# Row 7 of a routed-expert kernel becomes a fifth routed group, and the shared tiles of rows 2 to 7 move to the tail

**Profile.** How to read it: one execution, slowest core, us unless ns; L and a number is a source line. 1 busy time by engine, 2 the same in 40 slices (tenths; PEclk the granted TensorE clock), 3 DMA queues, 4 the chain that set the end, 5 groups by cost and what they waited for, 6 DMA issues and landing times.

```text
span 477.2 us, 13124 instructions
## 1 busy us (share of the span) xinstructions
PE 431.0 (90%) x4648; PEld 230.1 (48%) x4648; DVE 289.1 (61%) x1039; ACT 360.2 (75%) x559; POOL 244.0 (51%) x333
## 2 busy tenths in 40 slices
PE   2899898998998899999999998999998997899892
PEld 1322132432432345554454544554544477899892
DVE  6866473523734363658666476746374867658894
ACT  1688889989898687788867876778787846677660
POOL 5362450310288133222888861325888885567861
PEclk9999999999999899999999999999999999999996
DMA  6029659727313682563244874661113342334221
GB/s 171 1 86 250 143 168 309 194 78 205 52 34 128 156 166 67 161 166 86 79 128 100 218 143 129 149 163 43 58 51 80 84 106 68 102 86 109 80 74 34
DMA packets 82480, 56.12 MB, mean 118 GB/s; under 512 B 29040, under 2 KB 76784, under 8 KB 82416
## 3 DMA queue, kind: packets, MB, share of 16 engines
q1 hardware_dynamic: 78112, 47.74, 38.4%
q0 software_dynamic: 3584, 7.35, 5.5%
q10 hardware_dynamic: 720, 0.20, 0.2%
HBM read 22.62 MB, written 27.13 MB: 104 GB/s over the span
## 4 chain that ended last, share of the span: by engine, by line
PE 56%; DVE 15%; POOL 11%; issue 8%; ACT 4%; DMA 3%; SPq 1%; DVEq 0%; ACTq 0%; POOLq 0%
PE o_ps L646 16%; PE score L633 11%; POOL x_sorted L1398 4%; PE g_ps L755 3%; POOL y_back L1409 3%; PE g_ps L757 3%; PE g_ps L756 3%; PE d_ps L773 3%; DVE x_all L1228 3%; DVE hid L1185 2%; POOL hid_lo L1390 2%; PE d_ps L775 2%; PE d_ps L774 2%; ACT gate L901 1%; DMA y_back<-in_wd 1%
## 5 line engine op out<-in xcount | busy, mean ns | idle before, releaser
L880 ACT ACTIVATE attn<-score 128x1024 f32<-128x1024 f32 x256 | 256.7, 1027 | 57.5 <-PE score L633 55.9
L1390 POOL TENSOR_TENSOR hid_lo<-hid,hid_hi 128x256 f16<-128x256 f32 x119 | 81.8, 691 | 144.8 <-DVE hid_hi L1192 127.5
L646 PE MATMUL o_ps<-attn,vals 128*32 128x512 f32 x1024 | 137.3, 608 | 0.9 <-ACT o_t L887 0.7
L633 PE MATMUL score<-queries,keys 64*128 64x512 f16 x512 | 97.8, 388 | 4.3 <-ACT attn L880 3.0
L633 PEld LDWEIGHTS score<-queries,keys 64*128 64x128 f16 x512 | 24.1, 93 | 121.2 <-issue 77.4
L1185 DVE SCALAR_TENSOR_TENSOR hid<-g_ps,gate 128x256 f32<-128x256 f32 x102 | 43.2, 423 | 64.1 <-ACT gate L901 63.2
L901 ACT ACTIVATE gate<-g_ps 128x256 f32<-128x256 f32 x102 | 39.2, 384 | 14.2 <-PE g_ps L757 9.0
L755 PE MATMUL g_ps<-xt,w_hi 128*128 128x128 f16 x272 | 49.4, 220 | 0.0
L756 PE MATMUL g_ps<-xt,w_hi 128*128 128x128 f16 x272 | 49.3, 220 | 0.0
L757 PE MATMUL g_ps<-xt,w_lo 128*128 128x128 f16 x272 | 49.2, 220 | 0.0
L773 PE MATMUL d_ps<-w_hi,hid_hi 128*128 (+1 forms) x200 | 39.7, 224 | 4.4 <-DVE y_sb L1206 1.5
(11 more groups left out here) (215 smaller groups left out, 954.2 us busy)
## 6 DMA issues: line engine op xcount, KB each, us to landing
y_sorted<-y_sb SPq DMA_DIRECT2D x84, 64.0 KB
q_four<-q_parts SPq DMA_DIRECT2D x14, 256.0 KB, 2.6
queries<-q_four SPq DMA_DIRECT2D x14, 256.0 KB
k_four<-k_minus SPq DMA_DIRECT2D x14, 256.0 KB
keys<-k_four SPq DMA_DIRECT2D x14, 256.0 KB
x_sorted<-zeros SPq DMA_DIRECT2D x2, 1472.0 KB, 9.9
queries<-q_three SPq DMA_DIRECT2D x14, 192.0 KB
keys<-k_three SPq DMA_DIRECT2D x14, 192.0 KB
```

Of the source, the lines that this page charges most:

```text
L633: mm = pe.matmul(score[h][:, i, :], keys[b % 2][rows, 2 * j + h, kt * P:(kt + 1) * P], queries[b % 2][rows, 2 * j + h, :], start=True, sto ...
L646: mm = pe.matmul(o_ps[32 * i:32 * i + 32, :], vals[b % 2][:, kt, h:h + 32], attn[k % RING][:, i, :], start=(k == 0), stop=(k == UNITS - 1))
L880: act.activation(attn[k % RING][:, 2 * (u % 2):2 * (u % 2) + 2, :], score[u % 2][:, :, :], ACT.Sin, scale=SIN_SCALE).then_inc(sined, 1)
L1390: pool.tensor_tensor(hid_lo[i % HB][:, :], hid[i % HR][:, :], hid_hi[i % HB][:, :], ALU.subtract).then_inc(lo_by_pool, 1)
```

**Timings so far.**

| | before |
|---|---|
| median time of 3 runs | 479.1 us |
| profiled execution: time, span | 479.0 us, 477.2 us |
| PE busy | 431.0 us, 90% of the span |
| ACT busy | 360.2 us, 75% |
| DVE busy | 289.1 us, 61% |
| POOL busy | 244.0 us, 51% |
| last sine (start) | 379.7 us |
| granted TensorE clock, mean | 0.987 |

**Task.**

```python
def attention(x, Wq, bq, Wk, bk, Wv, bv, Wo, bo):        # 16 heads of 8
    logits = einsum('bhqd,bhkd->bhqk', Q, K) / sqrt(8)
    attn = sin(30.0 * logits)
    return einsum('bsd,ed->bse', heads(einsum('bhqk,bhkd->bhqd', attn, V)), Wo) + bo

def _expert(x, Wg, Wu, Wd):                              # hidden size 256
    return silu(x @ Wg.T) * (x @ Wu.T) @ Wd.T

def ffn(x, ...):                                         # 8 routed experts, top 2
    shared = _expert(x, Wg_s, Wu_s, Wd_s)
    probs = sigmoid(einsum('bsh,eh->bse', x, Wr) + rb)
    scores, idx = top_k(probs, 2)
    cw = (one_hot(idx, 8) * scores[..., None]).sum(-2)
    return shared + sum(cw[..., e:e + 1] * _expert(x, Wg[e], Wu[e], Wd[e]) for e in range(8))

x = x + attention(layernorm(x), ...)
x = x + ffn(layernorm(x), ...)
```

**Modification.**

- `ROUTE_GROUPS` gets a fifth group, row 7. `DENSE` and the full tiles are gone: 32 full tiles give way to 15 sparse ones, 131 tiles in all. Row 7's ranking, places, 8 scatters, 8 gathers and combine come in at slots of the tail, in buffers of their own (`x_sorted[2]`, `y_sorted[2]`, the semaphore `scattered[1]`). A third 1.4 MB clear of `x_sorted` is issued in row 2.
- Shared tiles are placed before slot 96 (rows 0 and 1), and from slot 256 on (rows 2 to 7): one in every 8 slots while a sparse tile is ready, the rest behind the last sparse tile. By the plan 61 tiles stand among the attention and 70 in the tail; slots 161 to 175 and 225 to 239 (every second one) lose 16 shared tiles. In the tail the sparse tiles end at slot 308 and 17 shared ones follow, to 325.
- A row's shared part may be added after its combine; its store waits for both. Row 7's combine stands at slot 334, three slots behind the last down product (331).
- In the tail the low half of the hidden product is made by DVE instead of POOL where a count of POOL's scatters, gathers (5 quarters of a slot each) and low halves (3 quarters) has POOL over two and a half slots behind. Before, DVE had it beside gathers only.

```diff
-ROUTE_GROUPS = [(0, 1), (2, 3), (4, 5), (6,)]
-DENSE = 7
+ROUTE_GROUPS = [(0, 1), (2, 3), (4, 5), (6,), (7,)]
...
 def plan():
-    shared = [(SLOTS * (j + 1) + S_COPYX2 + 3, (SHARED, j, t, None)) for j in range(ROWS - 1) for t in range(TT)]
+    shared = [(TAIL + E_TILES if j == ROWS - 1 else SLOTS * (j + 1) + S_COPYX2 + 3, (SHARED, j, t)) for j in range(ROWS) for t in range(TT)]
...
     for a in range(SLOTS + 1, TAIL, 2):
         queue = sparse if sparse and sparse[0][0] <= a else shared
-        if queue and queue[0][0] <= a:
+        if queue and queue[0][0] <= a and (queue is sparse or a < 3 * SLOTS):
...
-    late = [tile for _, tile in shared]
-    dense = [(SHARED, DENSE, t, None) for t in range(TT)] + [(FULL, DENSE, t, e) for t in range(TT) for e in range(ROUTED)]
     a = TAIL
-    while sparse or late or dense:
+    while sparse or shared:
         ready = sparse and sparse[0][0] <= a
-        other = not ready or (a - TAIL) % 3 == 0
-        if late and other:
-            tiles.append(late.pop(0))
-            slots.append(a)
-        elif a >= TAIL + E_TILES and dense and other:
-            tiles.append(dense.pop(0))
+        if shared and shared[0][0] <= a and (not ready or (a - TAIL) % 8 == 0):
+            tiles.append(shared.pop(0)[1])
             slots.append(a)
...
-_gathering = {a for slots in GATHER_SLOT for a in slots}
-LO_DVE = [i for i in HI_ACT if HID_SLOT[i] + 1 in _gathering or GATHER_SLOT[-1][-1] <= HID_SLOT[i] <= GATHER_SLOT[-1][-1] + 3]
+def lo_by_dve_tiles():
+    moves = [a for slots in GATHER_SLOT for a in slots] + [scatter_slot(g, k) for g in range(len(ROUTE_GROUPS)) for k in range(SCATTERS[g])]
+    out, free = [], 4 * (TAIL - 2 * SLOTS)
+    for a in range(TAIL - 2 * SLOTS, GU_SLOT[-1] + 2):
+        free = max(free, 4 * a)
+        for i in HI_ACT:
+            if HID_SLOT[i] + 1 == a:
+                if free > 4 * a + 10:
+                    out.append(i)
+                else:
+                    free += 3
+        free += 5 * moves.count(a)
+    return out
...
+def stores_at(a):
+    return [(g, row) for g, rows in enumerate(ROUTE_GROUPS) for row in range(len(rows))
+            if max(combine_slot(g, row) + 1, D_SLOT[LAST_TILE[SHARED, rows[row]]]) == a - 1]
...
 # read_down(i), DVE
-                if kind == FULL:
-                    dve.wait_ge(weight_ready, ROWS)
-                    wait_read(dve, TILES.index((FULL, row, t, e - 1) if e else (SHARED, row, t, None)))
-                    scale = weight[len(ROUTE_GROUPS) % 2][:, t, e:e + 1]
-                else:
-                    dve.wait_ge(x1_done, row + 1)
-                    scale = DOWN_UNSCALE
+                dve.wait_ge(x1_done, row + 1)
+                after = halves_summed(row, D_SLOT[i])
+                if after:
+                    dve.wait_ge((half_summed, combined)[after - 1], combined_rows(*HOME[row]))
...
+                if tail == E_PREFIX:
+                    ranks(len(ROUTE_GROUPS) - 1)
...
+                if tail == E_DISPATCH:
+                    parts(len(ROUTE_GROUPS) - 1)
+                if tail == E_DISPATCH + 1:
+                    places(len(ROUTE_GROUPS) - 1)
+                if tail == E_DISPATCH + 2:
+                    tile_experts(len(ROUTE_GROUPS) - 1)
+                if tail == E_DISPATCH + 7:
+                    shares(len(ROUTE_GROUPS) - 1)
```

More of the change, by code:

```diff
@@ L79 @@
 E_TILES = 13
+E_PREFIX, E_DISPATCH, E_SCATTER = 15, 16, 18
 PLACE_AT = {1: 2, 3: 3, 9: 4, 11: 5, 17: 6, 19: 7}
@@ L87 @@
 PREP_FIRST, PREP_EVERY = 12, 4
-ROUTE_GROUPS = [(0, 1), (2, 3), (4, 5), (6,)]
-DENSE = 7
+ROUTE_GROUPS = [(0, 1), (2, 3), (4, 5), (6,), (7,)]
+HOME = {j: (g, row) for g, rows in enumerate(ROUTE_GROUPS) for row, j in enumerate(rows)}
 GROUP_OF = {j: g for g, rows in enumerate(ROUTE_GROUPS) for j in rows}
@@ L108, in scatter_slot @@
 def scatter_slot(g, k):
-    return SLOTS * (ROUTE_GROUPS[g][-1] + 1) + S_SCATTER + k
+    last = ROUTE_GROUPS[g][-1]
+    return TAIL + E_SCATTER + k if last == ROWS - 1 else SLOTS * (last + 1) + S_SCATTER + k
 SCATTERS = [2 * TT * len(rows) for rows in ROUTE_GROUPS]
-SHARED, SPARSE, FULL = "shared", "sparse", "full"
+SHARED, SPARSE = "shared", "sparse"
 def plan():
-    shared = [(SLOTS * (j + 1) + S_COPYX2 + 3, (SHARED, j, t, None)) for j in range(ROWS - 1) for t in range(TT)]
-    sparse = [(scatter_slot(g, SCATTERS[g]) + 8, (SPARSE, g, i, None)) for g in range(len(ROUTE_GROUPS)) for i in range(GTILES[g])]
+    shared = [(TAIL + E_TILES if j == ROWS - 1 else SLOTS * (j + 1) + S_COPYX2 + 3, (SHARED, j, t)) for j in range(ROWS) for t in range(TT)]
+    sparse = [(scatter_slot(g, SCATTERS[g]) + 8, (SPARSE, g, i)) for g in range(len(ROUTE_GROUPS)) for i in range(GTILES[g])]
     tiles, slots = [], []
@@ L176 @@
 BATCHES = batches()
-LOADS = [range(RANK[TILES.index((SPARSE, g, k, None))], RANK[TILES.index((SPARSE, g, min(k + 1, GTILES[g] - 1), None))] + 1)
+LOADS = [range(RANK[TILES.index((SPARSE, g, k))], RANK[TILES.index((SPARSE, g, min(k + 1, GTILES[g] - 1)))] + 1)
          for g in range(len(ROUTE_GROUPS)) for k in range(0, GTILES[g], 2)]
@@ L225, in combine_slot @@
         return last + 6
-    return max(last + 8, TAIL + 16) if last + 8 >= TAIL else last + 8
-END = max(END, combine_slot(len(ROUTE_GROUPS) - 1, 0) + 3)
+    return max(last + 8, TAIL + 24) if last + 8 >= TAIL else last + 8
+END = max(END, combine_slot(len(ROUTE_GROUPS) - 1, 0) + 4)
 HI_ACT = [i for i, a in enumerate(HID_SLOT) if a >= TAIL + 2]
-_gathering = {a for slots in GATHER_SLOT for a in slots}
-LO_DVE = [i for i in HI_ACT if HID_SLOT[i] + 1 in _gathering or GATHER_SLOT[-1][-1] <= HID_SLOT[i] <= GATHER_SLOT[-1][-1] + 3]
+def lo_by_dve_tiles():
[11 more added lines that the diff above has]
+    return out
+LO_DVE = lo_by_dve_tiles()
 HI_DVE = [i for i in range(NT) if i not in HI_ACT]
@@ L257 @@
 ROWS_AT, Y_AT = at(ROW_SLOT), at(Y_SLOT)
-BATCH_AT = at([GU_SLOT[TILES.index((SPARSE, g, first, None))] - (1 if GU_SLOT[TILES.index((SPARSE, g, first, None))] > TAIL else 2) for g, first, _ in BATCHES])
+BATCH_AT = at([GU_SLOT[TILES.index((SPARSE, g, first))] - (1 if GU_SLOT[TILES.index((SPARSE, g, first))] > TAIL else 2) for g, first, _ in BATCHES])
 TURNED = 6
-for _j in range(ROWS - TURNED):
-    assert GU_SLOT[LAST_TILE[SHARED, _j]] < SLOTS * (_j + TURNED + 1) + S_XT2
 def scatters_at(a):
@@ L279, in combines_at, with halves_summed @@
     return [(g, row) for g, rows in enumerate(ROUTE_GROUPS) for row in range(len(rows)) if combine_slot(g, row) == a]
+def stores_at(a):
+    return [(g, row) for g, rows in enumerate(ROUTE_GROUPS) for row in range(len(rows))
+            if max(combine_slot(g, row) + 1, D_SLOT[LAST_TILE[SHARED, rows[row]]]) == a - 1]
+def halves_summed(j, a):
+    return min(max(a - combine_slot(*HOME[j]), 0), 2)
 def combined_rows(g, row):
@@ L339, in sine_attention_moe_kernel @@
         x2_t = [sb(f"x2_t{i}", [P, 2 * SEQ], F16) for i in range(TURNED)]
+        x2_t += [part[:, 0:2, :].rearrange("p h t -> p (h t)") for part in (keys[0], queries[0])]
         first_q, first_k = (x2_t[i][:, :].rearrange("p (h t) -> p h t", h=2) for i in range(2))
@@ L377, in sine_attention_moe_kernel @@
         q_four, k_four = (dram(n, (P, 4, SEQ), F16) for n in ("q_four", "k_four"))
-        x_sorted = [dram(f"x_sorted{i}", (MAXT * P, 2 * DM), F16) for i in range(2)]
-        y_sorted = [dram(f"y_sorted{i}", (MAXT * P, DM), F32) for i in range(2)]
+        x_sorted = [dram(f"x_sorted{i}", (MAXT * P, 2 * DM), F16) for i in range(3)]
+        y_sorted = [dram(f"y_sorted{i}", (n * P, DM), F32) for i, n in enumerate((MAXT, MAXT, GTILES[-1]))]
         ld_x0, ld_x1, ld_x, ld_id, ld_qk, ld_wv, ld_small, ld_wo, ld_r = (
@@ L404, in sine_attention_moe_kernel @@
             sem(n) for n in ("ranked", "pos_ready", "place_step", "places_ready", "experts_ready", "shares_ready"))
-        cleared, scattered, gathered = sem("cleared"), sem("scattered"), sems("gathered", 3)
+        cleared, scattered, gathered = sem("cleared"), sems("scattered", 2), sems("gathered", 3)
         xt_loaded, y_stored = sems("xt_loaded", XT), sems("y_stored", YR)
@@ L409, in sine_attention_moe_kernel, with sorted_at @@
         half_summed, combined, out_stored = sem("half_summed"), sem("combined"), sem("out_stored")
+        def sorted_at(g):
+            return 2 if g == len(ROUTE_GROUPS) - 1 else g % 2
         def x_row(b):
@@ L457, in scattered_by @@
         def scattered_by(g):
+            if g == len(ROUTE_GROUPS) - 1:
+                return 16 * SCATTERS[g]
             return 16 * (GATHERS_BEFORE[g] + SCATTERS[g])
@@ L511, in load_rows @@
                 ranks = LOADS[n]
-                _, g, tile, _ = TILES[ROUTED_TILES[ranks[0]]]
-                sync.wait_ge(scattered, scattered_by(g))
+                _, g, tile = TILES[ROUTED_TILES[ranks[0]]]
+                sync.wait_ge(scattered[g == len(ROUTE_GROUPS) - 1], scattered_by(g))
                 if n >= XT:
@@ L516, in load_rows @@
```

(67 more changed lines are left out.)

**Effect.** Run time went down by 0.56%.

The changed kernel takes 476.27 us, the median of 12 runs (474.39 to 478.97), against 479.11 us (478.08 to 481.10, 12 runs) for the kernel before. The ratio is 0.9944 with a 95% interval of 0.9925 to 0.9963: 2.8 us, or 0.6%, faster.

A forecast was written before the change was run, and what follows sets the result against it. The prediction took PE to set the attention's pace where tiles stand on every second slot, and the sines elsewhere. Its terms, 479.1 - 10 (attention) + 0 (tail) + 6 (end), gave about 475 us, range 468 to 482.

The forecast's parts named there:

- 16 tiles out of the attention give 10 us, at 0.56 to 1.0 us each: Attention: each removed shared tile gives back two slots' difference, 9 to 16 us for 16, of which 10 was taken.
- other work of the row fills part of the room: Attention: the reason given for taking only 10 us of the 9 to 16 us for 16 removed tiles.
- The tail nets to nothing: Tail: 4 us gained on POOL and 1 for one tile less, against about 3 for row 7 and 2 for sparse tiles.
- The relief of POOL: Start of the tail: low halves go to DVE while POOL is behind, put at 4 us gained.
- row 7's own work: Tail: row 7's ranking and places on DVE, about 3 us, and 15 more sparse tiles, about 2 us.
- 6 us more at the end: Behind the last tile: two combine passes of about 2 us, the last gathers' landing, only then the store; 6 us more.
- The strongest way to the other side: Tail: DVE, already busy 11.71 of 15 us, gets more work; 1.3 us a tile, about 483 us; slower overall had 0.18.
- The sum: Whole kernel: 479.1 - 10 (attention) + 0 (tail) + 6 (end), or about 475 us.

**Why the prediction held, and where its terms were off.**

The main cause of the outcome: two halves of the change, neither of which gains on its own, fit together. Routing row 7 takes 17 tiles out of the tail (with it alone the stretch from the last sine to PE's last matmul fell from 91.6 to 73.9 us), but makes the end wait for row 7's way back behind GpSimd's (POOL's) chain of 32 gathers for rows 4 to 7, at 1.25 us each; moving 16 shared tiles from the attention to the tail ends the attention 9 to 11 us sooner, starts that chain as much sooner, and fills the time of PE that routing freed.

| median us (ratio to before) | shared tiles among the attention | shared tiles in the tail |
|---|---|---|
| row 7 through all eight experts | 479.1 | 486.6 (1.018) |
| row 7 routed, low halves by the count | 478.0 (0.999) | 476.3 (0.9944) |

Without routing the move cost 7.6 us, with it the move gained 1.7 us. Routing alone, with the new rule for low halves, made no difference that can be measured, though PE then stood without a matmul for the last 22.4 us.

Point by point:

- "16 tiles out of the attention give 10 us, at 0.56 to 1.0 us each": the last sine started 8.7 us sooner in the changed kernel, and 10.8 us sooner with the move alone. The two emptied stretches gave 13.0 us, 0.8 for each tile, and 4.3 came back elsewhere, as the prediction had allowed for ("other work of the row fills part of the room"). The reading held in the main: from 240 to 260 us there were 16 sines instead of 12. In an emptied stretch (230 to 250 us) PE's weight loads waited 4.9 us for sines and ACT 2.3 us for PE, where before (230 to 256) ACT waited 5.9 us for PE and PE's loads 0.8 us for sines; so without tiles the two engines share the pace, and ACT doesn't set it alone. The clock was in no term. Most of the difference between 8.7 and 10.8 us arose about two stretches where it stood at half (274.5 and 353.0 us in the changed kernel): the eight slots behind the 241st sine took 15.0 us with the clock at half for 3.4 us, and 13.2 with the move alone and in the kernel before, at full clock.
- "The tail nets to nothing": 91.6 us before and 91.8 us after, from the last sine's start to the end of PE's last matmul. (The prediction gave the tail about 86 us, which is 5 too few; only the difference entered its sum.) The net was right by offsetting errors. The relief of POOL was put at 4 us; with the old rule put back, this stretch was 97.4 us, 5.6 us longer, and PE waited 5.3 us in all for low halves made by POOL instead of 0.6 us. The other part, row 7's own work, was given 5 us and comes to 6.8 by subtraction (5.6 + 1.0 for the tile less + 0.2). Of it the trace shows PE waiting 1.0 us for the mask of row 7's chosen experts and 3.5 us for transposed loads of sparse tiles, a wait that PE didn't have in the tail of before. The rest was not measured by itself. One gain stood in no term: PE's waits for DVE to read down products into `x_all` fell from 5.1 to 1.6 us.
- "6 us more at the end": 5.6 us, from 5.9 to 11.5 us behind PE's last matmul. The size was right and the reasons only half. The prediction took the 5.5 us of before, between the last DVE record and the end of the span, for the last store, and added the gathers and combine passes to it. The rows below show that 3.7 us of it was SyncE waiting for PE's queue to come to its end; that wait is hidden in the changed kernel, whose last DVE record is followed by 2.7 us. The two combine passes took 2.3 us together, not about 2 each. And the gathers came later than was reckoned with: the last one was issued 3.9 us behind PE's last matmul, as GpSimd's queue held five low halves, each waiting for ScalarE, before row 7's first gather. With the gathers four slots earlier and five more low halves on VectorE the kernel took 472.2 us. So the end is 3.9 + 2.5 (landing) + 2.3 + 2.7 = 11.4 us, and that it came to 6 us more is luck: store and passes were reckoned too long by about 4.5 us, and the 3.9 us of late gathers were not reckoned at all.
- "The strongest way to the other side, a tail at 1.3 us a tile for want of VectorE": VectorE was busy 14.29 of 15 us near the end of the tail, and the tail still took 91.8 us for 70 tiles, 1.31 us a tile counted that way, where the kernel before took 91.6 us for 71 (1.29). With yet more low halves on VectorE it took 91.5 us. In the other 15 us stretches from 371 us on it was busy 8.9 to 12.5 us, so it came near its limit in one stretch only, and did not set the pace. The price of this rival was off as well: 1.3 us a tile was the rate of the tail before, and 70 tiles at 1.3 are 91 us, 5 above the prediction's own 86, which would make 480 us and not 483.
- The sum, -10 + 0 + 6 = -4 us, against -2.8 us measured: -8.7 + 0.2 + 5.6 = -2.9 us in the profiled executions. By these figures the attention's term was 1.3 us too large, and that is the difference; but the twelve runs of the changed kernel span 4.6 us, so one execution can't settle a difference of that size. The clock differs between the two kernels in all executions: its mean was 0.972 to 0.984 in those of the changed kernel and 0.984 to 0.992 in 19 of the kernel before. What that costs no run here tested.

**What to carry to other kernels.**

A kernel whose last stage returns through a serial queue (here 8 gathers for each row at 1.25 us each on GpSimd) can have a last stage that the matmul count doesn't shorten; independent tiles moved beneath that wait cost little (16 of them here, with PE idle for 22.4 us before the move), and cost their full time (0.93 us each here) where no such wait exists. Measure both halves of such a change alone before dropping one: one was worth nothing and the other -7.6 us, and together they gained 2.8. When the end hangs on one queue, look at what stands ahead of its last items in program order: five small operations that waited for another engine stood ahead of eight gathers here, and issuing the gathers four slots earlier with those five moved to VectorE gave 4 us.

**What was not expected of the hardware.**

By the profile's account of waits, PE's instruction queue can come to its end several us after its last matmul, and the span waits for it. SyncE's waits at the end of the kernel before (the waits of the queue itself: us in total, times, longest):

```profile
SPq L292 <- PEq L292: 3.7, 1, 3.7
```

of the kernel with the move alone:

```profile
SPq L304 <- PEq L304: 6.2, 1, 6.2
```

and of the changed kernel, where row 7's gathers come after PE's last matmul and cover it:

```profile
SPq L314 <- PEq L314: 0.2, 1, 0.2
```

What PE's queue does in that time, the profile doesn't show. In the kernel before, the store was issued at 471.71 us, SyncE's wait for it was over at about 473.3, and the span ended at 477.2 us; so 1.6 of these 5.5 us are the store's.
